# Four buffers, earlier far ends and a 16-bit spread in a sheaf stage; logits kept in PSUM in a segment maximum

### Which function is being tuned?

```python
# second layer: logits of every edge, and their maximum by destination
e2 = ((efeat @ W_attn + b_attn).reshape(E, in_f, -1)) * feat[src][:, :, None]
seg_max = jax.ops.segment_max(e2, dst, num_segments=N)
...
# fourth layer
xs, xd = x[src], x[dst]
def reflection(a, b):
    h = jax.nn.relu(jnp.concatenate([a, b], axis=1) @ W1.T + b1)
    return h @ W2.T + b2
def householder(v):
    vn = v / jnp.maximum(jnp.linalg.norm(v, axis=1, keepdims=True), 1e-12)
    return jnp.eye(d)[None] - 2.0 * vn[:, :, None] * vn[:, None, :]
F_s, F_d = householder(reflection(xs, xd)), householder(reflection(xd, xs))
L_sd = -jnp.einsum('eki,ekj->eij', F_s, F_d)
coef = deg_inv_sqrt[src] * deg_inv_sqrt[dst]
msg_s = coef[:, None] * jnp.einsum('eij,ej->ei', L_sd, xd)
msg_d = coef[:, None] * jnp.einsum('eji,ej->ei', L_sd, xs)
out = x - jnp.zeros_like(x).at[src].add(msg_s) - jnp.zeros_like(x).at[dst].add(msg_d)
```

### What was edited?

In the sheaf stage the one-hots, the ends and the coefficients get four buffers in place of two. TensorE does `far_ends` of batch n+2 first in its turn, not behind the network; VectorE takes those ends out in mid-turn, not at its end, and makes its transposed one-hot three batches ahead. ScalarE copies the near ends ahead of the network, not behind the cast, and casts only the sources' half of the one-hots, 1024 columns in place of 2048. The destination's message is split on VectorE into three 16-bit parts by four operations of 128x128, and `spread` takes 24 matmuls in 16 bits in place of 8 in 32 bits. In the segment maximum the product is written over `net` in PSUM, the scans read it there, and TensorE's next `net` waits for the scans (`run_s`), not for the product (`logit_s`).

```diff
-        logit, run, run_e = sb("logit", [P, 2, 512]), sb("run", [P, 2, 2, 512]), sb("run_e", [P, 2, HB, 256])
+        run, run_e = sb("run", [P, 2, 2, 512]), sb("run_e", [P, 2, HB, 256])
...
-                nc.vector.tensor_tensor(logit[:, :, :], net[:, :, :], src_w[:, :, :], ALU.mult).then_inc(logit_s, 1)
+                nc.vector.tensor_tensor(net[:, :, :], net[:, :, :], src_w[:, :, :], ALU.mult).then_inc(logit_s, 1)
...
-                    last = nc.vector.tensor_tensor_scan(run[:, h, c, :], far[:, h, :], logit[:, c, :], before, ALU.add, ALU.max)
+                    last = nc.vector.tensor_tensor_scan(run[:, h, c, :], far[:, h, :], net[:, c, :], before, ALU.add, ALU.max)
...
-                wait(pe, logit_s, n)
+                wait(pe, run_s, n)
...
-        hot_16, hot = sb("hot_16", [P, 2, TB, P, 2], BF16), sb("hot", [P, 2, TB, P, 2])
+        hot_16, hot = sb("hot_16", [P, AHEAD, TB, P, 2], BF16), sb("hot", [P, AHEAD, TB, P])
...
+        both, rest, three = sb("both", [P, 2, TB, 2, D]), sb("rest", [P, TB, D]), sb("three", [P, 2, TB, 3 * D], BF16)
...
-                if inside(n + 2, total):
-                    far_hots(r.plus(2))
+                if inside(n + 3, total):
+                    far_hots(r.plus(3))
                 dve.wait_ge(sq_s, n + 1)
                 nc.vector.tensor_reduce(norm[:, :, :], sq[:, :, :, :], AX.X, ALU.add).then_inc(norm_s, 1)
+                if inside(n + 2, total):
+                    gather_ends(r.plus(2))
...
-                if inside(n + 2, total):
-                    gather_ends(r.plus(2))
+                dve.wait_ge(both_s, n + 1)
+                near = both[:, h, :, 1, :]
+                link(nc.vector.tensor_copy(three[:, h, :, 0:D], near))
+                link(nc.vector.tensor_tensor(rest[:, :, :], near, three[:, h, :, 0:D], ALU.subtract))
+                link(nc.vector.tensor_copy(three[:, h, :, D:2 * D], rest[:, :, :]))
+                nc.vector.tensor_tensor(three[:, h, :, 2 * D:3 * D], rest[:, :, :], three[:, h, :, D:2 * D],
+                                        ALU.subtract).then_inc(three_s, 1)
...
                 nc.scalar.activation(norm[:, :, :], norm[:, :, :], ACT.Sqrt).then_inc(root_s, 1)
+                if inside(n + 2, total):
+                    near_ends(r.plus(2))
                 if inside(n + 1, total):
                     network(n + 1)
                 act.wait_ge(hot_s, n + 1)
-                wait(act, used, n - 1)
-                wait(act, far_used, n - 1)
-                nc.scalar.copy(hot[:, h], hot_16[:, h]).then_inc(cast_s, 1)
-                if inside(n + 2, total):
-                    act.wait_ge(swap_s, 2 * n + 2)
-                    near_ends(r.plus(2))
+                wait(act, far_used, n - 3)
+                nc.scalar.copy(hot[:, slot].rearrange("q (a t) c -> q a c t", t=2), hot_16[:, slot, TB // 2:]).then_inc(cast_s, 1)
...
-                        last = nc.tensor.matmul(sums[:, bass.ds(b * D, D)], hot[:, h, k, :, j % 2], both[:, h, j, 1, :], start=False,
-                                                stop=True, skip_group_check=True)
+                        for part in range(3):
+                            last = nc.tensor.matmul(sums[:, bass.ds(b * D, D)], hot_16[:, slot, k, :, j % 2],
+                                                    three[:, h, j, part * D:(part + 1) * D], start=False, stop=True,
+                                                    skip_group_check=True)
...
+                if inside(n + 2, total):
+                    far_ends(n + 2)
                 if inside(n + 1, total):
-                    turned_ends(n + 1, 1 - h)
+                    turned_ends(r.plus(1))
...
-                if inside(n + 2, total):
-                    far_ends(q + 1, h)
```

More of the change, by code:

```diff
@@ L1888, in sheaf_messages @@
         lows, iota = sb("lows", [P, total, 2 * TB], BF16), sb("iota", [P, P, 2], BF16)
-        hot_16, hot = sb("hot_16", [P, 2, TB, P, 2], BF16), sb("hot", [P, 2, TB, P, 2])
+        hot_16, hot = sb("hot_16", [P, AHEAD, TB, P, 2], BF16), sb("hot", [P, AHEAD, TB, P])
         hot_t, outer = sb("hot_t", [P, TB * P], BF16), sb("outer", [P, 2, TB, NB * D])
-        ends, ends_t, hid = sb("ends", [P, 2, TB, 2, D]), sb("ends_t", [2 * D, TB * P]), sb("hid", [P, TB * P])
+        ends, ends_t, hid = sb("ends", [P, AHEAD, TB, 2, D]), sb("ends_t", [2 * D, TB * P]), sb("hid", [P, TB * P])
         vec, sq, swap = sb("vec", [P, TB, 2, D]), sb("sq", [P, TB, 2, D]), sb("swap", [P, TB, 2, D])
-        norm, dot, coef, msg = sb("norm", [P, TB, 2]), sb("dot", [P, TB, 2]), sb("coef", [P, 2, TB]), sb("msg", [P, TB, 2, D])
-        both = sb("both", [P, 2, TB, 2, D])
+        norm, dot, coef, msg = sb("norm", [P, TB, 2]), sb("dot", [P, TB, 2]), sb("coef", [P, AHEAD, TB]), sb("msg", [P, TB, 2, D])
+        both, rest, three = sb("both", [P, 2, TB, 2, D]), sb("rest", [P, TB, D]), sb("three", [P, 2, TB, 3 * D], BF16)
         xd, et_ps, hid_ps = ps("xd", [P, TB, HW]), ps("et_ps", [2 * D, TB * P]), ps("hid_ps", [P, TB * P])
@@ L1900, in sheaf_messages @@
         names = ("idx_s", "step", "hot_t_s", "hot_s", "cast_s", "xd_s", "ends_s", "near_s", "coef_s", "et_s", "ends_t_s", "hp_s", "hid_s",
-                 "v_s", "bias_s", "sq_s", "norm_s", "root_s", "swap_s", "both_s", "hi_s", "outer_s", "used", "far_used", "chain")
+                 "v_s", "bias_s", "sq_s", "norm_s", "root_s", "swap_s", "both_s", "three_s", "hi_s", "outer_s", "used", "far_used", "chain")
         (idx_s, step, hot_t_s, hot_s, cast_s, xd_s, ends_s, near_s, coef_s, et_s, ends_t_s, hp_s, hid_s,
-         v_s, bias_s, sq_s, norm_s, root_s, swap_s, both_s, hi_s, outer_s, used, far_used, chain) = map(sem, names)
+         v_s, bias_s, sq_s, norm_s, root_s, swap_s, both_s, three_s, hi_s, outer_s, used, far_used, chain) = map(sem, names)
         block = ctx.enter_context(nc.Block())
-        LINKS = 10
+        LINKS = 13
         shape = [P, TB, 2, D]
@@ L1939, in hots @@
             def hots(r):
-                n, h = r.n, r.mod(2)
-                wait(dve, cast_s, n - 1)
+                n, slot = r.n, r.mod(AHEAD)
+                wait(dve, cast_s, n - 3)
+                wait(dve, used, n - 3)
                 wide = [P, TB, P, 2]
                 now = lows[:, bass.ds(n, 1), :].rearrange("q o (a t) -> q (o a) t", t=2)
-                nc.vector.tensor_tensor(hot_16[:, h], now[:, :, None, :].to_broadcast(wide), iota[:, None, :, :].to_broadcast(wide),
+                nc.vector.tensor_tensor(hot_16[:, slot], now[:, :, None, :].to_broadcast(wide), iota[:, None, :, :].to_broadcast(wide),
                                         ALU.is_equal).then_inc(hot_s, 1)
             def gather_ends(r):
-                n, h, slot = r.n, r.mod(2), r.mod(AHEAD)
+                n, slot = r.n, r.mod(AHEAD)
                 dve.wait_ge(xd_s, n + 1)
-                nc.vector.tensor_copy(ends[:, h, :, 1, :], xd[:, :, 0:D]).then_inc(ends_s, 1)
+                wait(dve, et_s, n - 3)
+                nc.vector.tensor_copy(ends[:, slot, :, 1, :], xd[:, :, 0:D]).then_inc(ends_s, 1)
                 dve.wait_ge(gathered[slot], (r.div(AHEAD) + 1) * 16 * TB)
-                wait(dve, both_s, n - 1)
-                nc.vector.tensor_tensor(coef[:, h, :], xd[:, :, D], ring[:, slot, :, D], ALU.mult).then_inc(coef_s, 1)
+                wait(dve, both_s, n - 3)
+                nc.vector.tensor_tensor(coef[:, slot, :], xd[:, :, D], ring[:, slot, :, D], ALU.mult).then_inc(coef_s, 1)
             def spread_far(r):
@@ L1971, in turn @@
             def turn(r):
-                n, h = r.n, r.mod(2)
+                n, h, slot = r.n, r.mod(2), r.mod(AHEAD)
                 c = [LINKS * n]
@@ L2008, in turn @@
                 dve.wait_ge(near_s, n + 1)
-                reflect(ends[:, h])
-                nc.vector.tensor_tensor(swap[:, :, 1, :], ends[:, h, :, 0, :], msg[:, :, 0, :], ALU.subtract).then_inc(swap_s, 1)
-                nc.vector.tensor_tensor(swap[:, :, 0, :], ends[:, h, :, 1, :], msg[:, :, 1, :], ALU.subtract).then_inc(swap_s, 1)
+                reflect(ends[:, slot])
+                nc.vector.tensor_tensor(swap[:, :, 1, :], ends[:, slot, :, 0, :], msg[:, :, 0, :], ALU.subtract).then_inc(swap_s, 1)
+                nc.vector.tensor_tensor(swap[:, :, 0, :], ends[:, slot, :, 1, :], msg[:, :, 1, :], ALU.subtract).then_inc(swap_s, 1)
                 dve.wait_ge(swap_s, 2 * n + 2)
@@ L2016, in turn @@
                 nc.vector.tensor_tensor(both[:, h, :, :, :].rearrange("q t a d -> q t (a d)"), flat(msg),
-                                        coef[:, h, :, None].to_broadcast([P, TB, 2 * D]), ALU.mult).then_inc(both_s, 1)
-                if inside(n + 2, total):
-                    gather_ends(r.plus(2))
+                                        coef[:, slot, :, None].to_broadcast([P, TB, 2 * D]), ALU.mult).then_inc(both_s, 1)
+                dve.wait_ge(both_s, n + 1)
[5 more added lines that the diff above has]
```

(66 more changed lines are left out.)

### What does the profiler show before the change?

One profiled execution on the slowest core, in us unless ns is written; L12 is line 12 of the kernel. 1 busy time (PEld: TensorE's weight loads), 2 busy tenths in 40 slices (PEclk: granted clock), 3 DMA queues, 4 the chain that ended last, 5 costly groups with the idle time before them and its releaser, 6 DMA issues. The chain is left out here.

```text
span 7940.1 us, 115862 instructions
## 1 busy us (share of the span) xinstructions
PE 5660.7 (71%) x32708; PEld 3829.3 (48%) x32709; DVE 5405.0 (68%) x10090; ACT 1826.8 (23%) x2878; POOL 4178.6 (53%) x4125
## 2 busy tenths in 40 slices
PE   4444442564446888876999996545799889899888
PEld 2434342564444555554555553344344266666665
DVE  6666663643335999998999999899200177777776
ACT  0111110011102555552222221342000033333332
POOL 0777774777775777774777771000000255455552
PEclk9555555555557999998999998899899899999999
DMA  3222223321113333332111110221556411111110
GB/s 112 70 70 68 68 69 80 86 52 38 37 38 57 84 84 84 85 80 43 41 41 41 41 41 23 76 103 58 211 202 271 144 24 22 22 21 22 23 23 15
DMA packets 492401, 550.25 MB, mean 69 GB/s; under 512 B 130191, under 2 KB 395399, under 8 KB 478712
## 3 DMA queue, kind: packets, MB, share of 16 engines
q1 hardware_dynamic: 349464, 483.93, 18.6%
q0 software_dynamic: 131584, 43.10, 5.2%
q10 hardware_dynamic: 11232, 21.73, 1.0%
HBM read 452.30 MB, written 96.00 MB: 69 GB/s over the span
## 5 line engine op out<-in xcount | busy, mean ns | idle before, releaser
L1917 POOL DMA_INDIRECT sh_ring<-node,sh_idx x832 | 826.5, 993 | 2047.7 <-DVE sh_idx L2021 1329.9
L1551 POOL DMA_INDIRECT slots<-rec,row x832 | 859.4, 1033 | 349.4 <-issue 273.6
L1307 POOL DMA_INDIRECT mx_ring<-node,mx_idx x832 | 853.7, 1026 | 322.7 <-issue 248.3
L938 POOL DMA_INDIRECT mid_ring<-typed,mid_idx x832 | 837.9, 1007 | 258.8 <-issue 253.2
L446 POOL DMA_INDIRECT slots<-rank_staged,rank_row_i x782 | 795.5, 1017 | 262.2 <-issue 246.5
L1657 PE MATMUL sm_sums<-sm_both,sm_hot 128*128 128x512 f32 x1664 | 783.1, 593 | 0.2 <-DVE sm_both L1578 0.2
L426 PE MATMUL rank_found<-rank_next_sb,rank_hot_hi_t 26*128 26x128 f32 x1568 | 367.3, 424 | 574.1 <-ACT rank_next_sb L408 568.7
L2140 PE MATMUL sh_far_sums<-sh_outer,sh_hot 128*128 128x400 f32 x1664 | 734.2, 569 | 0.2 <-DVE sh_outer L1967 0.2
L1147 PE MATMUL mid_sums<-mid_ring,mid_hot_d 128*128 128x17 f32 x1664 | 391.7, 375 | 418.3 <-DMA mid_ring<-typed,mid_idx 418.3
L426 PEld LDWEIGHTS rank_found<-rank_next_sb,rank_hot_hi_t 26*128 26x128 f32 x1568 | 341.2, 325 | 599.2 <-issue 592.1
L1147 PEld LDWEIGHTS mid_sums<-mid_ring,mid_hot_d 128*128 128x128 f32 x1664 | 383.5, 312 | 434.4 <-issue 434.4
(11 more groups left out here) (399 smaller groups left out, 11772.7 us busy)
## 6 DMA issues: line engine op xcount, KB each, us to landing
strips<-near SPq DMA_DIRECT2D x100, 1562.5 KB, 8.8
mx_far<-far_row SPq DMA_DIRECT2D x208, 256.0 KB
rank_key_row<-key_rows SPq DMA_DIRECT2D x98, 512.0 KB
near<-adj_whole SPq DMA_DIRECT2D x175, 256.0 KB, 2.0
sm_low<-low_row SPq DMA_DIRECT2D x208, 128.0 KB
sh_low<-low_row SPq DMA_DIRECT2D x104, 256.0 KB, 3.1
feat_t<-mid_out ACTq DMA_DIRECT2D x104, 204.0 KB
mx_feat<-feat_t SPq DMA_DIRECT2D x208, 102.0 KB
```

What stands on the lines that cost most here:

```text
L938: pool.indirect_dma_start(ring[:, n % DEEP, j, 0:D], None, m.typed, bass.IndirectOffsetOnAxis(ap=idx[:, t:t + 1], axis=0)).then_inc(gather ...
L1307: pool.indirect_dma_start(ring[:, n % AHEAD, j, :], None, table, bass.IndirectOffsetOnAxis(ap=idx[:, t:t + 1], axis=0)).then_inc(gathered[ ...
L1551: pool.indirect_dma_start(m.slots2, bass.IndirectOffsetOnAxis(ap=row2[:, t:t + 1], axis=0), rec2[:, t, :], None).then_inc(m.ordered, 16)
L1917: pool.indirect_dma_start(ring[:, n % AHEAD, j, :], None, m.node20, bass.IndirectOffsetOnAxis(ap=idx[:, t:t + 1], axis=0)).then_inc(gather ...
```

### What were the times without the change?

| what | us |
|---|---|
| time, median of 3 | 7947.89 |
| profiled execution, its time and its span | 7941.89, 7940.1 |
| sheaf stage, first to last `sh_both` (103 turns) | 6335.7 to 7923.9 |
| sheaf, stretch 7300 to 7500: PE busy, DVE busy | 180.44, 143.56 of 200 |
| the same stretch: ACT busy, granted TensorE clock | 63.46, 0.91 |
| segment maximum, stretch 2500 to 3600: DVE busy | 1007.65 of 1100 |
| `mx_logit`, one product on DVE, 128x1024 f32 | 1.22 |

### What happened to the run time?

Change in run time: -3.1%.

The changed kernel takes 7699.11 us, the median of 8 runs (7689.44 to 7707.23), against 7947.67 us for the kernel before (median of 8): ratio 0.969, 95% interval 0.9675 to 0.9704, 248.6 us less. The profiled execution took 7691.51 us, its span is 7689.7 us.

A forecast was written before the change was run, and what follows sets the result against it. The prediction took TensorE and VectorE, waiting for each other in the sheaf stage, as the bound, with VectorE the limit afterwards. 370 us of waits less 137 added and 25 remaining gave about 205 us saved: 7743 us, range 7690 to 7825.

The forecast's parts named there:

- The sum 370 - 137 - 25: Sheaf stage: VectorE's waits, less its added work, less waits that stay, in us; about 205 us saved.
- The ring: Sheaf stage, 15.42 us a turn: TensorE and VectorE wait for each other, so neither engine alone is the limit.
- Waits taken away: Sheaf stage: VectorE's waits for network vectors, far ends and squares, about 370 us, go, except about 25 us.
- Work added: VectorE, sheaf stage: four 128x128 operations at 0.29 us plus gaps, some 1.3 us a turn, 137 us in 104 turns.
- VectorE as the new limit: Sheaf stage: VectorE becomes the limit, about 11.7 us of old work and 1.3 us of new, 13.0 us a turn.
- The 16-bit spread: TensorE, sheaf stage: spread in 16 bits takes work off TensorE, which should keep it just below VectorE; no size given.
- halved cast: ScalarE, sheaf stage: cast halved and not held by the previous batch's sums, so ScalarE should be free for the squares.
- The clock: TensorE, sheaf stage: removing its wait may end the lower-clock stretches that every other turn shows; no size given.
- The feared case: TensorE's clock falls every turn and it stays the limit, near 16 us a turn, about 8010 us; slower given 0.05.
- The near ends' earlier copy: ScalarE, sheaf stage: near ends copied ahead of the network, so TensorE's transposes should no longer wait, 153.0 us before.
- The far ends: Sheaf stage: far ends picked at the turn's start, a batch early, to remove VectorE's 107.4 us wait for them.
- The segment maximum: Nothing expected: product into PSUM takes about the same, scans keep their 1271 ns, `net` already starts about when scans end.

The follow-up runs named there:

- the experiment with the logits in SBUF: The kernel before with only the 16-bit spread added (split on VectorE, 24 matmuls), old order and old segment maximum kept: 7767.58 us, ratio 0.9751.

### Why the prediction came true, and where its reasons did not

The main cause of the 248.6 us: before, TensorE set the turn of the sheaf stage, 15.42 us. In nearly every turn it waited 1.53 us for the near ends, behind ScalarE's cast (busy 1435.2 us and waiting 153.0 us, together the whole stage of 1588.2 us), and some 1.07 us a turn, 110 us in all, went to a lower clock. The change takes the near-ends wait out of TensorE's turn, and the turn falls to the 13.02 us that VectorE needs. Reordering with four buffers, the spread left in 32 bits, gave more than the whole change: 7638.56 us, 12.59 us a turn, at full clock. With ScalarE's old order put back into that kernel, TensorE waited 0.93 us a turn again and it took 7762.21 us. That the lower clock came from the wait is not shown by itself: no run changed the clock alone.

- The time. Forecast was 7743 us within 7690 to 7825; it came out at 7699.11 us. The forecast gain of 205 us was 44 us short. (The sum 370 - 137 - 25 is 208; the forecast turn of 13.0 us with 0.2 to 0.3 us of waits would give about 225.)
- The ring. The forecast said that TensorE and VectorE wait for each other. This step was wrong. TensorE never waited for VectorE; all of its idle time was the wait for ScalarE, whose cast waited in turn for TensorE's own sums of the sources. VectorE's waits were what was left over in a turn that TensorE set: its longest, 7.3 to 7.4 us for the far ends, stood in the five turns of 23.94 us in which TensorE ran at half clock without a gap. The sum holds all the same, because VectorE is the limit afterwards, and whatever it had waited for then drops out.
- Waits taken away. The sum was 370 us of VectorE's waits less 25 that stay, 345 us. Measured, its waits that the trace names fell from 368.4 to 13.8 us in the stage, by 355. This term was right, 10 us short.
- Work added. Four operations at 0.29 us with gaps, 1.3 us a turn, 137 us, was too much: without its named waits VectorE's turn rose by some 1.04 us, 108 us in the stage. This 29 us is most of what the forecast was short of. The four operations with the gaps before them took 122 us, 15 less than forecast; 13 of these are the price, taken from a subtraction of two tiles, while two of the four are copies from one tile, which take 227 and 228 ns against the subtractions' 293. The other 14 us are old work of VectorE's that took less, and no single instruction accounts for them. The Trainium skill's page "VectorE: DVE Perf Modes", in "The perf-mode tier table", says that a 32-bit copy within SBUF runs at twice the rate while a 32-bit operation on two tensors does not; the trace agrees, 65 ns less for 128 columns, though the copies here write 16 bits, which the table does not list.
- VectorE as the new limit. Right: with ScalarE's old order but the rest of the change kept, VectorE had no waits left on TensorE, and the kernel took 7678.44 us, 12.90 us a turn.
- The 16-bit spread, forecast to keep TensorE below VectorE. It does, by 1.2 us a turn (0.75 against 1.95 us), but with the new order TensorE was already below: with the 32-bit spread at full clock it needs 12.59 us, the split makes VectorE need 12.9 to 13.0. So this part, with the halved cast that goes with it, costs some 60 us once the order is there. Alone on the old order it gave 183 us, since TensorE set that turn. The profile before had the numbers: a turn at full clock of 14.36 us with 1.5 us of wait in it leaves 12.8 us of TensorE work, already under VectorE's 13.0 with the split.
- The clock, which the removal of the wait was to keep up. It did not: 0.92 before, 0.91 after. TensorE now idles because VectorE is the limit, up to 1.9 us at the network; where one of these waits lasted 1.66 us, four matmul records of the sources' sum took 2.89 us behind it in place of 1.6. The feared case, a TensorE that stays the limit at the lower clock, did not come: its busy time after, the slower matmuls included, is 12.46 us a turn. With the order alone TensorE had no gap and the clock was 1.00.
- The near ends' earlier copy, named as what frees the transposes. Not by its place: put back behind the cast with the cast still free, the kernel took 7697.73 us, the same, and TensorE had no wait for the near ends. It is the cast's old wait for the sums of the batch before, together with the copy behind it, that held TensorE; the copy ahead of a cast that waits was not tried. The halved cast is no shorter either: 1995 ns against 1899.
- The far ends. The forecast named their earlier place as what ends VectorE's 107.4 us of waits for them. With their place put back, spread in 32 bits, no such wait returned, and the kernel took 7661.07 us, 12.68 us a turn against 12.59. With ScalarE's old order, though, far ends and buffers changed and the 32-bit spread, the turn was 13.65 us against the old 15.42, at clock 1.00. Of these 1.77 us, 1.07 are the lower clock that is gone, since a turn at full clock had been 14.35 us; 0.6 are a shorter wait, 0.93 us in place of 1.53; the rest is TensorE's own work. That the wait is shorter because 0.75 us of matmuls for the far ends now stand ahead of the transposes is likely but was not tried, and the four buffers were not taken back alone.
- The segment maximum, where nothing was forecast, gave about 10 us: 1121.8 against 1131.4 us from first to last scan, and 1121.7 to 1125.6 us in every other kernel with the logits in PSUM against 1136.0 with them in SBUF. The scans account for little of it (1267 against 1271 ns, 414 of them, under 2 us). Most is a wait of VectorE's for the source rows that ScalarE hands on, 9.8 us in 22 times before and 1.7 us in 2 after; as often, TensorE had waited for the gather of those rows. In the experiment with the logits in SBUF it is 13.3 us in 26. Why the gathered rows come in time with the logits in PSUM stays open.

### What carries over to other kernels?

Before moving work from one engine to another, add up what each engine needs per turn without its waits, at full clock: the reordering already brought TensorE's 12.59 us below what the move would make VectorE need, so the move cost 60 us. Two ways to shorten one turn need not add up (312 and 183 us alone, 249 together), so try each part by itself before both are kept. Look at the single turns and not only at their mean: five of 102 turns, at half clock, held 36.6 of the 107.4 us that VectorE waited for the far ends. And to see what a wait is worth, put it back in a kernel whose limit is the engine that waits: in one limited by VectorE the same old order on ScalarE gained some 20 us, in one limited by TensorE it cost 1.06 us a turn.

### What did the hardware show that was not expected?

- A cast of half the columns took as long. ScalarE's 1024 columns, written with steps of 128 elements between neighbours, took 1995 ns; 2048 columns written in order took 1899, and 1024 columns that ScalarE copied in order out of PSUM, on 32 partitions, took 997. The Trainium skill's page "SBUF — State Buffer", in "Door 1: The DMA port swizzle", says that each access that crosses into a new line of 16 bytes pays a penalty, which such steps do at every element. These runs agree with it, but that section does not speak of ScalarE, and no run changed the step alone.
- More idle time on TensorE went with a higher clock, not a lower one. In the changed kernel, with one wait of up to 1.9 us in about every second turn, the granted clock was 0.91; with ScalarE's old order put back, two short waits in most turns, none over 1.0 us and together more idle time (114.2 us against 50.7 in 1200), it was 0.99. That second kernel was the faster by some 20 us, and VectorE's waits for TensorE, 10.5 us in 1200 in the first, were gone in it. No run changed the length of a wait alone.
- The lower clock could last a whole turn. In the kernel before, five turns took 23.94 us in place of 14.35: behind a wait of 1.54 us TensorE ran without a gap, 19 us of the turn at granted clock 0.50, the lower of its two levels (1.2 and 2.4 GHz).
- The product and scans in PSUM cost nothing against SBUF: 1229 against 1221 ns, and 1267 against 1271 ns.
